# Expert stage with two fixed tiles per expert, a planned rest, and stationary weights

**Trace summary.** The page is one execution under the profiler, slowest core; times in us unless marked ns, Lnnn a source line. Parts: engine busy times, 40 slices in busy tenths (PEclk is TensorE's granted clock), DMA queues, the critical chain, the costliest instruction groups (busy, mean ns, idle before and its releaser), DMA issues.

```text
span 1177.1 us, 18595 instructions
## 1 busy us (share of the span) xinstructions
PE 990.5 (84%) x3629; PEld 597.4 (51%) x3630; DVE 509.4 (43%) x1290; ACT 280.8 (24%) x804; POOL 555.8 (47%) x532
## 2 busy tenths in 40 slices
PE   6999998839973834649999999999999999985998
PEld 2434344314533313236767676767766677763443
DVE  2756566424541614423443444444433444431454
ACT  3121314101211022013333333333333333321000
POOL 0505053730776372746556565666555566553000
PEclk9999999969895875769999999999999999996999
DMA  9730000000010100426656667776667676623998
GB/s 338 275 99 27 1 28 36 23 1 27 36 23 1 58 1 6 143 75 231 231 197 214 230 224 244 252 237 220 235 205 240 215 239 218 224 98 129 423 423 330
DMA packets 62597, 189.95 MB, mean 161 GB/s; under 512 B 18742, under 2 KB 19382, under 8 KB 58344
## 3 DMA queue, kind: packets, MB, share of 16 engines
q1 hardware_dynamic: 32472, 118.18, 26.9%
q0 software_dynamic: 30096, 71.43, 19.7%
HBM read 157.34 MB, written 51.49 MB: 177 GB/s over the span
## 4 chain that ended last, share of the span: by engine, by line
PE 68%; issue 9%; another core or an unknown queue 7%; DVE 5%; DMA 4%; ACT 3%; DVEq 1%; SPq 1%; ACTq 0%; POOLq 0%
PE bank L1326 23%; PE bank L1334 12%; PE bank L1148 10%; PE bank L1321 6%; PE bank L1386 5%; PE bank L1159 3%; DMA wqkv<-y_rows 2%; PE bank L1215 2%; PE bank L1341 2%; PE bank L1109 2%; PE bank L1192 1%; PE bank L1227 1%; PE bank L1169 1%; DMA front<-in_w_mod 1%
## 5 line engine op out<-in xcount | busy, mean ns | idle before, releaser
L1326 PE MATMUL bank<-wqkv,h2T 128*128 x1280 | 309.8, 385 | 0.0
L1326 PEld LDWEIGHTS bank<-wqkv,h2T 128*128 128x128 f32 x1280 | 232.0, 191 | 30.2
L545 POOL DMA_INDIRECT y_rows<-front,sid x160 | 164.6, 1029 | 175.1 <-issue 69.5
L535 POOL DMA_INDIRECT front<-h_rows,gid x165 | 170.0, 1030 | 64.0 <-issue 47.3
L1334 PE MATMUL bank<-wqkv,front 128*128 x320 | 168.1, 607 | 15.5 <-issue 7.8
L506 POOL DMA_INDIRECT slot_table<-pair,place x128 | 125.8, 983 | 85.2 <-DVE place L876 47.3
L682 ACT ACTIVATE h2T<-bank 128x512 f32<-128x512 f32 x161 | 96.1, 597 | 227.6 <-PE bank L1321 172.1
L1321 PEld LDWEIGHTS bank<-const,front 128*128 128x128 f32 x644 | 81.1, 143 | 106.3 <-issue 104.0
L1048 DVE SCALAR_TENSOR_TENSOR front<-bank,wgt,front 128x128 f32<-128x128 f32 x160 | 56.2, 351 | 179.5 <-ACT front L688 107.9
L1056 DVE COPY front<-bank 128x512 f32<-128x512 f32 x160 | 110.5, 691 | 49.2 <-PE bank L1334 27.7
L1148 PE MATMUL bank<-wqkv,front 128*128 128x512 f32 x256 | 113.1, 602 | 3.3 <-ACT front L597 3.3
(11 more groups left out here) (184 smaller groups left out, 890.2 us busy)
## 6 DMA issues: line engine op xcount, KB each, us to landing
wqkv<-in_experts SPq DMA_DIRECT2D x64, 768.0 KB
front<-y_rows SPq DMA_DIRECT2D x24, 1024.0 KB, 12.9
wqkv<-y_rows SPq DMA_DIRECT2D x8, 1024.0 KB, 15.2
front<-in_w_mod SPq DMA_DIRECT2D x6, 1024.0 KB, 12.0
x<-in_x SPq DMA_DIRECT2D x4, 1024.0 KB, 11.8
h_rows<-h SPq DMA_DIRECT2D x4, 1024.0 KB
out_dram<-x SPq DMA_DIRECT2D x16, 256.0 KB, 13.5
rows_a<-mod_rows SPq DMA_DIRECT2D x12, 256.0 KB, 3.5
```

The lines of the kernel that those rows point to most:

```text
L535: pool.indirect_dma_start(out=xg[s], out_offset=None, in_=h2_rows[:, :], in_offset=bass.IndirectOffsetOnAxis(ap=gid[:, s:s + 1], axis=0), ...
L545: pool.indirect_dma_start(out=y_rows[:, :], out_offset=bass.IndirectOffsetOnAxis(ap=sid[:, s:s + 1], axis=0), in_=yb[s % YBUFS], in_offset ...
L1326: mm = pe.matmul(bank[2 + s % 2][:, 0:GU], xT[s % 4][:, k, :], wqkv[:, bass.ds(w + k * GU, GU)], start=(k == 0), stop=(k == KC - 1))
```

**Old kernel.**

| what | value |
|---|---|
| median of three runs | 1181.05 us (1177.15 to 1186.73) |
| profiled execution, its own time | 1178.88 us |
| span of its trace | 1177.1 us |
| PE busy | 990.5 us (84%) |
| PEld (weight loads of PE) busy | 597.4 us (51%) |
| DVE, ACT, POOL busy | 509.4, 280.8, 555.8 us |
| chain that ended last: share on PE | 68% |

**Computes.**

```python
logits = x @ gate_w.T                                   # 2048 x 64
topv, topi = jax.lax.top_k(logits, 8)
rw = jax.nn.softmax(topv, axis=-1)
W = jnp.zeros((N, 64)).at[jnp.arange(N)[:, None], topi].set(rw)
gu = jnp.einsum('nh,eih->nei', x, gu_w)                 # 2 x 128 inner columns per expert
gate, up = gu[..., :128], gu[..., 128:]
inter_w = jax.nn.silu(gate) * up * W[:, :, None]
out = jnp.einsum('nei,ehi->nh', inter_w, dp_w)          # back to 512
out = out + sigmoid(x @ sh_gate1_w.T) * shared_expert(x)
```

**Patch.** The list of tiles becomes two parts. The first 128 tiles are fixed: two for each of the 64 experts, in order, whatever the counts; column, routing-weight column and weight slot follow from the loop index. The rest, what an expert has beyond two tiles, is planned, in rounds of 8 (at least one round), and every tile of the rest loads its own 768 KB of weights into slot `s % 4`. Only the rest waits for the plan on GpSimd and ScalarE; TensorE still waits for it before the first tile. `gate_up` makes the weights stationary and the transposed tokens moving, so that the inner result comes out as `down` needs it, and `turn_inter` with its copy is gone. The routing weight is applied to the result of `down`. PSUM buffers for `down` go from two to four.

```diff
-            def gate_up(t, s, w):
-                for k in range(KC):
-                    mm = pe.matmul(bank[2 + s % 2][:, 0:GU], xT[s % 4][:, k, :], wqkv[:, bass.ds(w + k * GU, GU)],
-                                   start=(k == 0), stop=(k == KC - 1))
+            def gate_up(s, slot):
+                for j in range(2):
+                    for k in range(KC):
+                        at = slot * WROW + k * GU + j * INNER
+                        mm = pe.matmul(bank[2 + s % 2][:, j * P:(j + 1) * P], wqkv[:, at:at + INNER], xT[s % 4][:, k, :],
+                                       start=(k == 0), stop=(k == KC - 1))
                 mm.then_inc(s_G, 1)
...
-            def turn_inter(t, s):
-                pe.wait_ge(s_in, t + 1)
...
-                pe.transpose(bank[6 + s % 2][:, 0:P], inter[s % 2], ident).then_inc(s_I, 1)
...
+            def down(t, s, slot):
                 pe.wait_ge(s_in, t + 1)
+                if not (isinstance(t, int) and t < 4):
+                    pe.wait_ge(s_y, t - 3)
+                at = slot * WROW + KC * GU
+                pe.matmul(bank[4 + s % 4][:, :], inter[s % 2], wqkv[:, at:at + D], start=True, stop=True).then_inc(s_d, 1)
...
+            def round_pe(r, extra=False):
                 for s in range(ROUND):
                     t = r * ROUND + s
                     turn(t + 1, r + (s + 1) // ROUND, (s + 1) % ROUND)
...
+                    slot = slot_of(s, extra)
+                    if extra:
+                        pe.wait_ge(s_w[slot], r * (16 * ROUND // WSLOTS) + (16 * (s // WSLOTS + 1) - 16 * BASE_ROUNDS))
+                    else:
+                        pe.wait_ge(s_w[slot], r * 16 + 16)
                     pe.wait_ge(s_xT, t + 1)
...
+                    gate_up(s, slot)
+                    if not (isinstance(t, int) and t < 1):
+                        down(t - 1, (s - 1) % ROUND, slot_of((s - 1) % ROUND, extra))
...
+            def extra_w(r, s):
+                e = sp.value_load(plan[0:1, 1, bass.ds(r * ROUND + s, 1)], min_val=1, max_val=EXPERTS)
+                if isinstance(r, int) and s < WSLOTS:
+                    sp.wait_ge(s_d, (r - 1) * ROUND + BASE * (s + 1))
+                else:
+                    sp.wait_ge(s_d, r * ROUND + (s - WSLOTS + 1))
+                apart(sp)
+                load_w(e, s % WSLOTS)
...
             def gated(t, s):
-                ve.wait_ge(s_wgt, t + 1)
                 ve.wait_ge(s_sl, t + 1)
...
+                    ve.wait_ge(s_d, t - 1)
+                ve.tensor_tensor(inter[s % 2], bank[2 + s % 2][:, INNER:GU], act[s % 2], ALU.mult).then_inc(s_in, 1)
...
-                ve.tensor_copy(yb[s % YBUFS], bank[4 + s % 2][:, :]).then_inc(s_y, 1)
-            def take_inter(t, s):
...
+                ve.tensor_scalar(yb[s % YBUFS], bank[4 + s % 4][:, :], wgt[:, s:s + 1], None, ALU.mult).then_inc(s_y, 1)
...
-            step(t0, ve.tensor_scalar(tiles_f[:, :], tiles_f[:, :], 1.0, None, ALU.max))
+            step(t0, ve.tensor_scalar(tiles_f[:, :], tiles_f[:, :], -float(BASE), 0.0, ALU.add, ALU.max))
```

More of the change, by code:

```diff
@@ L47 @@
 XW = D + EXPERTS
-EXPERT_TILES = TOKENS * TOPK // P + EXPERTS
-PLAN = EXPERT_TILES + 8
+BASE = 2
+BASE_TILES = BASE * EXPERTS
+EXTRA_TILES = TOKENS * TOPK // P
+PLAN = EXTRA_TILES + 8
 ROUND = 8
@@ L53 @@
 YBUFS = 4
-ROUNDS = EXPERT_TILES // ROUND
-assert AHEAD <= ROUND == PLAN - EXPERT_TILES
+BASE_ROUNDS = BASE_TILES // ROUND
+ROUNDS = BASE_ROUNDS + EXTRA_TILES // ROUND
+assert AHEAD <= ROUND == PLAN - EXTRA_TILES == BASE * WSLOTS
 DUMMY_COL = EV * SLOT_COLS
@@ L181, in build @@
         plan_f = sb("plan_f", [1, 2, PLAN])
-        plan = sb("plan", [1, 2, PLAN], I32)
-        cum_i = sb("cum_i", [1, EV], I32)
+        plan = sb("plan", [1, 2, BASE_TILES + PLAN], I32)
         rounds_f = sb("rounds_f", [1, 1])
@@ L190, in build @@
         xT = [h2T[:, i, :].rearrange("p (k t) -> p k t", k=KC) for i in range(4)]
-        act, inter, iT = ([region[5][:, (2 * j + i) * P:(2 * j + i + 1) * P] for i in range(2)] for j in range(3))
+        act, inter = ([region[5][:, (2 * j + i) * P:(2 * j + i + 1) * P] for i in range(2)] for j in range(2))
         yb = [region[4][:, i * D:(i + 1) * D] for i in range(YBUFS)]
@@ L297, in build @@
         s_plan = sem("s_plan")
-        s_w = sem("s_w")
+        s_w = [sem(f"s_w{i}") for i in range(WSLOTS)]
         s_xg = [sem(f"s_xg{i}") for i in range(ROUND)]
@@ L308, in build @@
         s_in = sem("s_in")
-        s_I = sem("s_I")
-        s_iT = sem("s_iT")
         s_d = sem("s_d")
@@ L348, in rounds_used, with base_col @@
         def rounds_used(eng):
-            return eng.value_load(rounds_i[0:1, 0:1], min_val=0, max_val=ROUNDS - 1) + 1
+            return eng.value_load(rounds_i[0:1, 0:1], min_val=0, max_val=ROUNDS - BASE_ROUNDS - 1) + (BASE_ROUNDS + 1)
+        def base_col(r, s):
+            return r * (WSLOTS * SLOT_COLS) + (SLOT_COLS * (s // BASE + 1) + s % BASE)
         block = ctx.enter_context(nc.Block())
@@ L423, in _, with load_w @@
                     load_rows_b(b + 1)
[L426 to L433, removed]
+            def load_w(e, slot):
+                sp.dma_start(wqkv[:, slot * WROW:(slot + 1) * WROW],
+                             experts[bass.ds(e, 1)].rearrange("o p w -> (o p) w")).then_inc(s_w[slot], 16)
+            for j in range(WSLOTS):
+                load_w(j + 1, j)
             for done in s_scat:
@@ L441, in _ @@
                              slots[:, :].rearrange("(p c) w -> p (c w)", p=P)[:, i * n:(i + 1) * n]).then_inc(s_tbl[i], 16)
-            sp.wait_ge(s_plan, 2)
[L445 to L454, removed]
+            with sp.Fori(1, BASE_ROUNDS) as r:
+                for j in range(WSLOTS):
+                    sp.wait_ge(s_d, r * ROUND + (BASE * (j + 1) - ROUND))
+                    apart(sp)
+                    load_w(r * WSLOTS + (j + 1), j)
+            def extra_w(r, s):
[4 more added lines that the diff above has]
+                    sp.wait_ge(s_d, r * ROUND + (s - WSLOTS + 1))
+                apart(sp)
+                load_w(e, s % WSLOTS)
+            sp.wait_ge(s_plan, 2)
+            for s in range(ROUND):
+                extra_w(BASE_ROUNDS, s)
             used = rounds_used(sp)
+            with sp.Fori(BASE_ROUNDS + 1, ROUNDS) as r:
+                with sp.If(r < used):
+                    for s in range(ROUND):
+                        extra_w(r, s)
             for landed in s_sc:
@@ L561, in _ @@
             round_pool(0)
+            with pool.Fori(1, BASE_ROUNDS) as r:
+                round_pool(r)
+            pool.wait_ge(s_plan, 2)
+            round_pool(BASE_ROUNDS)
             used = rounds_used(pool)
-            with pool.Fori(1, ROUNDS) as r:
+            with pool.Fori(BASE_ROUNDS + 1, ROUNDS) as r:
                 with pool.If(r < used):
@@ L710, in _ @@
             round_act(0)
+            with sc.Fori(1, BASE_ROUNDS) as r:
+                round_act(r)
+            sc.wait_ge(s_plan, 2)
+            round_act(BASE_ROUNDS, extra=True)
             used = rounds_used(sc)
-            with sc.Fori(1, ROUNDS) as r:
+            with sc.Fori(BASE_ROUNDS + 1, ROUNDS) as r:
                 with sc.If(r < used):
-                    round_act(r)
+                    round_act(r, extra=True)
         @block.vector
@@ L1021, in _ @@
             step(t0, ve.tensor_copy(cum[:, :], bank[6][0:EV, 1:2]))
[L1022 to L1023 removed]
+            step(t0, ve.tensor_scalar(rounds_f[:, :], bank[6][0:1, 8 + EV - 1:8 + EV], -1.0, 0.0, ALU.add, ALU.max))
             step(t0, ve.tensor_copy(rounds_i[:, :], rounds_f[:, :]))
@@ L1029, in _, with tokens @@
             step(t0, ve.tensor_scalar(plan_f[:, 1, :], bank[7][0:1, 256:256 + PLAN], float(EV - 1), None, ALU.min))
[L1030 to L1036, removed]
+            step(t0, ve.tensor_scalar(plan_f[:, 0, :], plan_f[:, 0, :], float(BASE), float(DUMMY_COL), ALU.add, ALU.min))
+            ve.tensor_copy(plan[:, 0, BASE_TILES:BASE_TILES + PLAN], plan_f[:, 0, :]).then_inc(s_plan, 1)
+            ve.tensor_copy(plan[:, 1, BASE_TILES:BASE_TILES + PLAN], plan_f[:, 1, :]).then_inc(s_plan, 1)
+            def tokens(r, s, extra=False):
+                r, s = r + s // ROUND, s % ROUND
+                t = r * ROUND + s
+                if extra:
+                    col = ve.value_load(plan[0:1, 0, bass.ds(t, 1)], min_val=0, max_val=DUMMY_COL)
+                else:
+                    col = base_col(r, s)
                 if not (isinstance(t, int) and t < ROUND):
                     ve.wait_ge(s_T, t - ROUND + 1)
-                ve.tensor_scalar(gid[:, n:n + 1], tbl[:, bass.ds(col, 1)], TOPK.bit_length() - 1, None,
+                ve.tensor_scalar(gid[:, s:s + 1], tbl[:, bass.ds(col, 1)], TOPK.bit_length() - 1, None,
                                  ALU.logical_shift_right).then_inc(s_gid, 1)
             def gated(t, s):
-                ve.wait_ge(s_wgt, t + 1)
                 ve.wait_ge(s_sl, t + 1)
```

(73 more changed lines are left out.)

18 lines of the change are left out of this document (9 added, 9 removed).

**Outcome.** Slower: a run takes 2.1% more time than it did.

| | before | after |
|---|---|---|
| median of ten runs each, on one chip | 1183.95 us (1175.45 to 1198.47) | 1208.28 us (1202.53 to 1212.47) |
| span of the trace | 1177.1 us | 1209.0 us |

The ratio is 1.0213, with a 95% interval of 1.0179 to 1.0246: slower by two per cent. The page of the kernel after: span and instructions; busy time of engines; the chain that ended last; and costly groups (line, engine, operation | busy us, mean ns | idle time before it, releaser).

A forecast was written before the change was run, and what follows sets the result against it. TensorE was taken to bound the expert stage in a steady stretch. 1181 - 9 (streaming) - 30 (waits) + 15 (late weights) gave about 1157 us, put at 1152 for sooner gathers; range 1115 to 1190 us.

The forecast's parts named there:

- 160 tiles before and after, in a stage of 560 us that bounds the kernel: Expert stage: tiles expected to stay 160, 128 fixed and four rounds of rest; before, they took 560 us, 3.50 us each.
- A tile streams in 3.05 to 3.10 us instead of 3.13: TensorE in the expert stage: one transpose less and 16 gate-and-up records of 128 columns, 5 to 13 us less in all.
- Half of the 59 us of waits goes away: Expert stage beyond pure streaming (start, tail, pauses at rounds, waits between engines): some 30 of 59 us saved.
- The slack for the inner result: Expert stage: the inner result gets a whole gate-and-up to be ready, one of two reasons for some 30 us less waiting.
- 15 us for late weights of the rest: Tiles of the rest: 32 loads of 768 KB, each with about two tiles' time to land, add 15 us.
- 5 us because gathers start a little sooner: Gathers: an earlier start takes the forecast from about 1157 us to 1152 us.
- The DMA has room; if it hasn't, 1215 us: Fixed tiles: some 310 GB/s needed, ceiling about 340, so it just fits; otherwise the time is near 1215 us.
- the slower way: Fixed tiles: DMA holds only 250 GB/s, two tiles take 7.6 us, time near 1215 us; slower by over 1%: chance 0.12.

**Why the prediction was wrong.**

The prediction was 1152 us, a gain of some 29 us; the kernel takes 1208.28 us beside 1183.95, 2.1% longer (ratio 1.0179 to 1.0246). Its steps:

- **160 tiles before and after, in a stage of 560 us that bounds the kernel.** Right: 160 tiles, and 28 of the 32 us between the two profiled spans lie in the stage, which now takes 588 us.
- **A tile streams in 3.05 to 3.10 us instead of 3.13**, from gate and up as 16 records of 128 columns and one transpose less. Right: 3.08 to 3.09 us where nothing is late, some 8 us in all.
- **Half of the 59 us of waits goes away**, because the inner result has a whole gate-and-up to be ready and the fixed tiles need no register loads. This step failed: the waits grew to 588 - 160 x 3.08 = 95 us. Against the 29 us forecast that is 66 us more, which outweighs the whole miss of 56 us. Its two reasons part here. With gate-and-up and the transpose as before, and the fixed tiles kept, the waits were 33 us, 26 less than before: that half held, nearly in full. The slack for the inner result, counted as a gain, came with the loss.
- **15 us for late weights of the rest.** Too much: TensorE waited 2.6 us in all for expert weights (0.2 us in the kernel with gate-and-up and the transpose as before), and a tile of the rest takes 3.74 us against 3.61 of the fixed ones before it, some 4 us over 32 tiles.
- **5 us because gathers start a little sooner.** Wrong: the first gather starts at 515.4 us against 512.0 before, and the first transposes of the stage, at 519.14 against 515.75, 3.4 us later.
- **The DMA has room; if it hasn't, 1215 us.** The first half is right, and the second named a time near the measured one with the wrong cause. With an eighth of the expert weights loaded, the DMA share fell from 0.77 to 0.51 and the kernel still took 1208.14 us (ratio 1.0152). With the tokens stationary again the DMA carried 284 GB/s at 3.18 us a tile, more than the 250 that the slower way took as its limit.

**The main cause: the transpose of the inner result was also the place where TensorE waited, in each tile, for ScalarE and VectorE ahead of gate-and-up. Without it TensorE runs ahead once a signal is late, and from about the 13th tile on its completion signals reach the other engines up to 4 us late, in two tiles of three.** In an undisturbed tile the gated product that the transpose waited for is ready 0.5 us ahead of gate-and-up, and the wait costs nothing. In the changed kernel gate-and-up started before that product had ended in 74 of the 112 tiles from 16 to 127, up to 3.3 us before; in the kernel before, in none. ScalarE's activation, the first reader of gate-and-up, waits 104.8 us in 560 to 960 us for signals that the profile can't place, against 13.3 before. The gated product, the down product, the scatter and the gather behind it are all late, and TensorE waits in its turn: 15.6 us for the gated product ahead of down, 13.1 us for rows after those of the first tile, and 12.9 us in the middle of gate-and-up products, where the profile names nothing that it waits for.

Four measurements carry it. With gate-and-up and the transpose as before, and the fixed tiles, the planned rest and the late routing weight kept, the kernel takes 1157.18 us, ratio 0.9723 (0.9672 to 0.9774): the plan gains 2.8%, and the part that was put back costs 4.9 points (1.0213 against 0.9723, from two chips). Cutting that kernel's products so that it has as many records as the change gives 0.9834 with prompt signals (late in 6% of tiles 16 to 63), so the number of records does not make them late. With the changed kernel and a single added wait, for the gated product of the tile before, ahead of gate-and-up, the ratio is 0.9932 (0.9905 to 0.9959), on a chip where before takes 1161 us. With that wait in tiles 64 to 127 alone, within one execution, a tile takes 3.52 us without it, 3.34 with it and 3.64 without it again (in the changed kernel 3.56, 3.61 and 3.74), and the signals are late in 77% of the tiles ahead of the waiting ones, in 23% of these and in 56% of those behind.

How much of the 4.9 points the wait alone explains is open: the kernel with the wait in all tiles took 1154 us, beside 1157 with gate-and-up and the transpose as before, but on two chips on which the kernel before differs by 2.4%, so the ratios, 0.9932 and 0.9723, differ where the times don't. The wait in 64 of 160 tiles gave 1.4 points.

What stays open is why a signal is held. Late signals go with stretches in which GpSimd issues its gathers and scatters back to back, 0.31 us apart: 61 of the 65 gate-ups that ended in the 2nd or a later one of such a run were late, and 12 of the 43 others; before the change it was 7 of 10 and 6 of 104. So some signals were late before the change too, but few tiles met such a run. A 0.48 us memset between gather and scatter made most signals prompt (17% late in tiles 16 to 63), with a ratio of 0.9933 (0.99 to 0.9966), but on the chip with the faster kernel before, without the changed kernel beside it. So GpSimd's runs may cause the late signals, or be their result: it isn't settled. Nor is it known how the memset would do on the other chips.

The Trainium skill ("Perfetto Trace Analysis", section "Tensor Engine Instruction (MATMUL, LD_WEIGHTS)") says that the recorded end of a matmul is computed from its size, and that the semaphore is updated only once PSUM has acknowledged the written bytes. The trace agrees that a recorded end is no signal: a product with its end at 661.2 us released its reader at 665.01. What delayed the update no run here shows.

**What to carry to other kernels.**

Before an instruction is dropped, look at the waits that it carries: a wait that costs nothing in an undisturbed tile may be what keeps the engines in step after a disturbed one, and slack given to the fastest engine may come back as lateness elsewhere. Read when the consumer starts, not when the producer's record ends: waits that the profile puts down to "remote" on a single core, and several signals of one engine arriving together, were here signals that came up to 4 us behind the recorded work. When a change has several parts, run them apart: here one part gained 2.8% and another cost 4.9 points.

**What the runs showed of the hardware.**

- TensorE's completion signals can come microseconds after the modelled end of the last record, several at once: up to 4.0 us in the changed kernel, and 4.7 us in a stretch of the kernel with half of gate and up, with TensorE idle for part of that time. The median is 0.04 us in the kernel before.
- While a signal is late TensorE can stop in the middle of a product: 29 stops in 22 of 160 products of the changed kernel, 0.4 to 1.2 us from one record to the next, each product going on 0.1 us ahead of a signal. What stops it no run shows.
- A gather of 32 rows of 576 floats by GpSimd takes 0.93 us, one of 128 rows 1.03 us: nearly all of it is fixed.
- A load with 128 moving float32 columns goes at 0.112 us a record (16 in 528.45 to 530.24). The Trainium skill ("TensorE: Matmul & The Clock Gate", section "Back-to-back issue gap") gives 81 ns a matmul for a sustained stream of pairs of a weight load and a matmul at 128 columns; for these float32 records the measurement is longer, and it decides.
